# A timetable for the value and side rounds of an attention stage, with ten probability buffers and a swap of row halves shared by two steps

## The chip, the cores and the metric

The kernel runs on the eight cores of one Trainium2 chip, each with one of the eight sequences of the batch and with the same program. The metric is the device time of the slowest core in microseconds. The programmer writes the instruction streams of the five engines by hand, with semaphores between them: TensorE (PE) multiplies, VectorE (DVE) and ScalarE (ACT) work element by element, GpSimd (POOL) and SyncE (SP) issue transfers here. Each engine takes its instructions in the order written.

## The reference

One transformer layer on x of 8 x 2048 x 1024: pre-norm attention with 16 heads of 64, then a gated feed-forward part of width 4096.

```python
h = _layernorm(x)
q, k, v = einsum('bsd,hde->bhse', h, wq / wk / wv) + bq / bk / bv
scores = softmax(einsum('bhse,bhte->bhst', q, k) / 8)
att = einsum('bhst,bhte->bhse', scores, v)
x = x + att.transpose(0, 2, 1, 3).reshape(b, s, 1024) @ wo.T + bo
h = _layernorm(x)
h = silu(h @ w1.T * s1) * (h @ w2.T * s2)
h = gelu(h @ h1.T * sh1)
h = gelu(h @ h2.T * sh2)
x = x + h @ w3.T * s3
```

## The kernel before, in words

A core first normalizes its 2048 rows, transposes them, and projects what the first head pair needs (0 to 92 us). Then come the attention steps, which the change is about; then the bridge: the outer projections (L1077) for the second half of the rows and their LayerNorm; then the feed-forward part, where the large products run as seven products in place of eight (L1217).

**Steps.** Heads are taken in pairs j = 0 to 7, two heads on the two halves of the 128 rows of TensorE. A block is one pair and 512 queries; it has 16 steps, one for each 128 keys, and there are NB = 32 blocks, so NS = 512 steps. `units` orders the blocks in 16 units of 32 steps. In a step TensorE computes scores(it) (L546 to L565), two matmuls of 64 rows side by side, into one of two pairs of PSUM banks; ScalarE takes the exponential of both (L740) into one of the buffers of `pbuf`, as bfloat16; TensorE multiplies by the values, values(a, second) (L567 to L597). Scores of step it wait for the exponential of step it - 2, which frees their banks.

**Value rounds and the swap.** Two matmuls side by side make a round. A step's value product needs two rounds: in each, the upper and the lower half of the rows (keys) work for different heads, into banks 4 and 5, and in the second they are swapped. Both halves add into the same banks, so the second round of a step waits for the first by the semaphore `rnd`: a turn. The first round of step a uses the swap in which the second of step a - 1 ended, so there is one turn a step. A fixed table by c = it % 16 (L669 to L698) says which two value rounds follow which scores: usually the second of it - 3 and the first of it - 2. The second round's semaphore `att` lets the exponential of six steps later write the buffer.

**A block's end.** After 16 steps VectorE copies banks 4 and 5 to SBUF (keep_block, L895 to L900); only then may the next block's first value round start. SP gathers the two rows of denominators (den_rows, L427), VectorE inverts them (recip, L902), SP writes them to DRAM and reads them back to all partitions (den_rep, L434), VectorE multiplies (divide, L906) and puts the result where the block's queries were. These stand in the VectorE and SP programs at steps c = 2, at recip_at and at c = 8 of the next block but one.

**Side work.** The other TensorE work of this stage comes in `items`, in one order: "q" and "k" (projections of a later pair, half the rows at a time), "nq" and "nk" (sums of squares, whose maximum gives the shift of the exponential), "v" (values of pairs 4 to 7), "o" (output projection with residual and LayerNorm sums, first half of the rows), "l" (LayerNorm statistics). An item is 16 rounds (2 for norms, 4 full matmuls for the two "l") in banks 6 and 7, with its own swap after half of the rounds; the next item waits until VectorE has emptied the banks (finish, L913). The planner (L181 to L220) gives each step up to three or four side rounds, two on average (`pace`), and leaves steps free after an item. "o" items wait until block 23 is divided, and start at step o_not_before. Behind the last "l" come a Newton step (L758) and sixteen LayerNorm applications (ln_apply, L765; `ap_at`) on VectorE.

**Memory and transfers.** GpSimd's queue loads the weights of the side items, each behind the item that used the buffer last, then the residual tiles (xres_load, four buffers), and then the feed-forward weights: the first four tiles (wtile, L1113) early, as their slots lie where only the transposes of the start used the memory (`xt`).

## Time and profile before

| | us |
|---|---|
| median of 3 runs (2970.08 to 2972.56) | 2970.51 |
| the profiled execution | 2974.35 |
| its span on the slowest core, core 3 | 2972.8 |
| spans of the eight cores | 2948.9 to 2972.8 |
| TensorE busy / VectorE busy / ScalarE busy | 2831.9 / 1351.5 / 902.4 |
| exponentials of the attention steps, first to last start | 92.4 to 709.6 |

The profile is taken on the slowest core, in one execution; its times count from the start of the span. A matmul's row shows some 0.38 us of latency, while matmuls that follow each other start 0.215 us apart, so a stretch is read from the starts. "Idle before" is the time in which the engine stood still ahead of an instruction, with the one that ended it.

### The profile page before, as it was taken

How to read it: one execution, taken by the hardware profiler on the slowest of the kernel's cores; microseconds unless marked ns; L12 is line 12 of the kernel's file. 1: busy time of each engine (PE TensorE's matmuls, PEld its weight loads, DVE VectorE, ACT ScalarE, POOL GpSimd, SP SyncE). 2: the span in 40 equal slices, each digit the busy share in tenths (PEclk: the TensorE clock that was granted, in tenths of full speed). 3: DMA queues.
4: the chain of work that ended last, by engine and by line, in shares of the span. 5: the costliest groups of instructions: out<-in, count | busy, mean ns of one | idle time of the engine just before them, and what ended most of it. 6: DMA issues, size and time to landing. Idle time of an engine off the chain costs nothing.

```text
span 2972.8 us, 42624 instructions; the slowest of 8 cores (2948.9 to 2972.8 us)
## 1 busy us (share of the span) xinstructions
PE 2831.9 (95%) x15194; PEld 1301.8 (44%) x15194; DVE 1351.5 (45%) x1796; ACT 902.4 (30%) x980; POOL 178.9 (6%) x339
## 2 busy tenths in 40 slices
PE   4999989886999999999999999999999999999999
PEld 2444444442444444444444444444444444444444
DVE  5433334366744344446344455334333336444474
ACT  5699888884211111111111110111111111111100
POOL 0000000010111000000000000111000000000000
PEclk9999999998999999999999999999999999999999
DMA  7111122152675455556445477655444556555564
GB/s 166 16 23 27 25 35 41 44 118 63 123 130 77 69 100 101 101 101 147 97 96 96 96 170 188 104 78 75 78 96 96 97 100 145 101 102 102 101 159 130
DMA packets 107065, 283.47 MB, mean 95 GB/s; under 512 B 29168, under 2 KB 46704, under 8 KB 87152
## 3 DMA queue, kind: packets, MB, share of 16 engines
q0 software_dynamic: 47984, 202.20, 39.0%
q1 hardware_dynamic: 58880, 78.55, 9.1%
q8 instruction: 131, 2.15, 0.3%
q14 instruction: 70, 0.57, 0.1%
HBM read 439.63 MB, written 34.73 MB: 160 GB/s over the span
## 4 chain that ended last, share of the span: by engine, by line
PE 84%; DVE 5%; DMA 5%; issue 3%; ACT 2%; SPq 0%; DVEq 0%; ACTq 0%; POOLq 0%
PE ps_f L1217 55%; PE ps_f L1249 14%; PE ps_f L593 6%; PE ps_f L662 5%; PE ps_f L560 3%; ACT pbuf L740 2%; DMA mat<-bsp 1%; DMA xr<-xtm 1%; DMA raw<-w 1%; PE ps_f L506 1%; DVE sO L900 1%; DVE lnacc L144 1%; DMA rb<-dend 1%; PE ps_f L1077 1%; DVE sE L899 1%
## 5 line engine op out<-in xcount | busy, mean ns | idle before, releaser
L1217 PE MATMUL ps_f<-mat,wsum 128*128 128x512 bf16 x5760 | 1260.7, 380 | 12.7 <-DVE mat L1461 7.8
L1217 PEld LDWEIGHTS ps_f<-mat,wsum 128*128 128x128 bf16 x5760 | 563.9, 98 | 697.7 <-issue 22.6
L740 ACT ACTIVATE pbuf<-ps_f,cneg 128x1024 bf16<-128x1024 f32 x512 | 546.7, 1114 | 91.1 <-PE ps_f L560 84.9
L1217 PE MATMUL ps_f<-mat,raw 128*128 128x512 bf16 x2304 | 509.0, 379 | 0.0
L1249 PE MATMUL ps_f<-mat,raw 128*128 128x512 bf16 x2048 | 443.3, 379 | 3.8 <-DMA raw<-w 3.8
L593 PE MATMUL ps_f<-pbuf,v_sb 64*128 64x512 bf16 x2048 | 324.3, 382 | 39.5 <-DVE sO L900 37.6
L1217 PEld LDWEIGHTS ps_f<-mat,raw 128*128 128x128 bf16 x2304 | 225.5, 98 | 271.8 <-issue 0.2
L1249 PEld LDWEIGHTS ps_f<-mat,raw 128*128 128x128 bf16 x2048 | 199.9, 98 | 247.0 <-issue 7.0
L1524 DVE TENSOR_TENSOR c2buf<-ps_f,c2buf 128x512 f32<-128x512 f32 x72 | 49.8, 691 | 508.4 <-PE ps_f L1217 508.4
L1359 ACT ACTIVATE btile<-ps_f,sh_sb 128x512 bf16<-128x512 f32 x64 | 44.0, 687 | 599.4 <-PE ps_f L1217 599.4
L560 PE MATMUL ps_f<-q_sb,k_sb 64*128 64x512 bf16 x1024 | 205.2, 383 | 13.9 <-ACT pbuf L740 11.1
L593 PEld LDWEIGHTS ps_f<-pbuf,v_sb 64*128 64x128 bf16 x2048 | 122.1, 94 | 156.2 <-issue 98.4
L1333 ACT ACTIVATE silu<-ps_f,s_sb 128x1024 bf16<-128x1024 f32 x64 | 71.3, 1115 | 355.0 <-PE ps_f L1249 355.0
L1475 DVE TENSOR_TENSOR c1buf<-ps_f,c1buf 128x512 f32<-128x512 f32 x72 | 49.8, 691 | 219.9 <-PE ps_f L1217 219.9
L662 PE MATMUL ps_f<-xnh,wqk 64*128 64x512 bf16 x928 | 137.5, 378 | 1.3 <-DVE nmx L971 0.6
L1371 ACT ACTIVATE mat<-c2buf,sh_sb 128x512 bf16<-128x512 f32 x64 | 46.2, 722 | 290.8 <-DVE c2buf L1527 290.8
L1343 ACT ACTIVATE c1buf<-ps_f 128x512 f32<-128x512 f32 x72 | 43.0, 597 | 229.4 <-PE ps_f L1217 207.5
L1096 POOL DMA_DIRECT2D raw<-h x64 | 33.9, 529 | 1231.3 <-PE ps_f L1217 1169.8
L1374 ACT ACTIVATE mat<-c1buf,sh_sb 128x512 bf16<-128x512 f32 x64 | 46.2, 722 | 187.7 <-DVE c1buf L1545 187.7
L1542 DVE TENSOR_TENSOR c1buf<-ps_f,c1buf 128x512 f32<-128x512 f32 x72 | 49.8, 691 | 113.8 <-PE ps_f L1217 113.8
L560 PEld LDWEIGHTS ps_f<-q_sb,k_sb 64*128 64x128 bf16 x1024 | 60.8, 94 | 92.3 <-issue 59.5
L1362 ACT ACTIVATE btile<-ps_f,sh_sb 128x512 bf16<-128x512 f32 x64 | 44.0, 687 | 170.7 <-PE ps_f L1217 170.7
(146 smaller groups left out, 1807.7 us busy)
## 6 DMA issues: line engine op xcount, KB each, us to landing
raw<-h POOLq DMA_DIRECT2D x128, 1024.0 KB, 11.0
raw<-w POOLq DMA_DIRECT2D x128, 256.0 KB, 3.8
raw<-w POOLq DMA_DIRECT2D x16, 1024.0 KB, 12.6
bsp<-btile SPq DMA_DIRECT2D x60, 256.0 KB, 12.1
mat<-bsp SPq DMA_DIRECT2D x8, 1920.0 KB, 13.4
xr<-xtm SPq DMA_DIRECT2D x16, 512.0 KB, 11.4
rb<-dend SPq DMA_DIRECT2D x64, 128.0 KB, 4.7
xres<-xst POOLq DMA_DIRECT2D x32, 256.0 KB, 5.1
```

Of the source, the lines that this page charges most:

```text
L560: ins = t.matmul(pbank(2 * (it % 2) + hh), k_sb[p0:p0 + 64, j * S + c * 128: j * S + (c + 1) * 128], q_sb[p0:p0 + 64, j * S + qb * 512: j ...
L593: ins = t.matmul(pbank(4 + hh), v_sb[p0:p0 + 64, o:o + 128], pbuf[p0:p0 + 64, (a % 6) * 1024 + hh * 512:(a % 6) * 1024 + (hh + 1) * 512], ...
L662: ins = t.matmul(pbank(6 + u), lhs, rhs, start=(k == 0 and not second), stop=(k == nr - 1 and second))
L740: sc.activation(pbuf[:, (it % 6) * 1024:(it % 6 + 1) * 1024], ps_f[:, (it % 2) * 1024:(it % 2 + 1) * 1024], AF.Exp, bias=cneg[:, u:u + 1]) ...
L1217: ins = t.matmul(dst, wt[:, k * 128:(k + 1) * 128], mat[:, k * 512:(k + 1) * 512], start=(start and k == 0), stop=(k == NP - 1), skip_grou ...
L1249: ins = t.matmul(half(c, second)[:, nn * 512:(nn + 1) * 512], wt[:, k * 128:(k + 1) * 128], xn[hf][:, k * 1024 + nn * 512: k * 1024 + (nn ...
L1333: sc.activation(silu_t[c % 2], half(c, 0), AF.Silu, scale=s1_sb[:, m:m + 1]).then_inc(sem["silu"], 1)
L1371: sc.activation(mats[nxt["B22"]][:, i * 512:(i + 1) * 512], c2buf, AF.Gelu, scale=ssb[:, i + NP:i + NP + 1]).then_inc(sem["b22"], 1)
L1374: sc.activation(mats[nxt["B11"]][:, i * 512:(i + 1) * 512], c1buf, AF.Gelu, scale=ssb[:, i:i + 1]).then_inc(sem["b11"], 1)
L1475: v.tensor_add(c1buf, bank(g, "Z"), c1buf).then_inc(sem["s"], 1)
L1524: v.tensor_add(c2buf, bank(g, "W"), c2buf).then_inc(sem["ca"], 1)
L1542: v.tensor_sub(c1buf, bank(g, "X"), c1buf).then_inc(sem["cb"], 1)
```

## The change

The ring of probability buffers goes from six to ten, down into the memory of `xt`. Value rounds come in groups of four: first rounds of steps a and a + 1, then second rounds of both, and the swap alternates from group to group; one turn serves two steps. The planner is new: it walks through the steps with an estimated clock counted in rounds (an exponential each 4.7 rounds, or 5.3 from the "o" items on; values ready 5.85 rounds behind the exponential's start; 2.1 rounds for a turn; times for evictions), and puts a value round or a side round wherever one is ready, side rounds first unless the values are five steps late. In a step the program issues the scores, the value rounds put ahead of any side round (`v_lead`), the side rounds, and the other value rounds (`v_rest`). Block copies, denominators, reciprocals and divides take their steps from the table (`end_at`, `recip_at`, `div_at`); "o" items may start five steps earlier; the LayerNorm applications are spread over 24 steps instead of 16. The first four feed-forward weight tiles now wait for the last value round, and residual tiles 16 to 19 are issued ahead of them.

```diff
--- before.py
+++ after.py
...
-    pbuf = at("pbuf", 147456, 6144, BF16)
+    pbuf = at("pbuf", 139264, 10240, BF16)
...
-        o_not_before = 25 * TC + 10
-        def recip_at(I):
-            return 7 if I == NB - 1 else 10
-        pace = 2.0
+        o_not_before = 25 * TC + 5
+        RING = 10
+        def value_round(q):
+            return 4 * (q // 4) // 2 + q % 2, q % 4 // 2
...
+        def item_rounds(x):
+            return {"l": 0, "nq": 1, "nk": 1}.get(items[x][0], KD)
+        def value_ready():
+            if st["q"] >= 2 * NS:
+                return None
+            a, second = value_round(st["q"])
+            I, c = a // TC, a % TC
+            if a >= len(pexp):
+                return None
+            if second:
+                return st["turn"] + 2.1 if a % 2 == 0 else st["t"]
+            ready = pexp[a] + 5.85
+            if c == 0 and I:
+                ready = max(ready, copied[I - 1])
+            if I == 16:
+                if ("v", c // 2) not in clean:
+                    return None
+                ready = max(ready, clean[("v", c // 2)])
+            return ready
+        def side_ready(s):
+            if st["x"] >= len(items):
+                return None
+            item = items[st["x"]]
...
+            if st["r"] == 0:
+                ready = st["banks"]
+                if kind in ("nq", "nk"):
+                    ready = max(ready, squared[(kind[1],) + item[1:]])
+                elif kind == "o" and s < o_not_before:
+                    return None
+                elif kind == "l":
+                    ready = max(ready, st["vfree"] + 0.5)
+                return ready
+            return st["half"] + 2.3 if st["r"] == item_rounds(st["x"]) else st["t"]
+        def put_value(s):
+            a, second = value_round(st["q"])
+            st["t"] = max(st["t"], value_ready())
+            if not second:
+                st["turn"] = st["t"]
+            elif a % TC == TC - 1:
+                st["vfree"] = max(st["vfree"], st["t"] + 2.55) + 6.0
+                copied[a // TC] = st["vfree"] + 0.7
+                end_at[a // TC] = s
+                if not side[s]:
+                    end_leads.add(a // TC)
+            (v_rest if side[s] else v_lead)[s] += 1
+            st["q"] += 1
+            st["t"] += 1
+        def put_side(s):
+            x, item = st["x"], items[st["x"]]
+            kind, nr = item[0], item_rounds(x)
+            st["t"] = max(st["t"], side_ready(s))
+            side[s].append((x, st["r"]))
+            if st["r"] == nr - 1:
+                st["half"] = st["t"]
+            st["t"] += 6 if kind == "l" else 1
+            st["r"] += 1
+            if st["r"] >= 2 * nr:
+                begin = max(st["vfree"], st["t"] + 1.4)
+                evict, more = {"q": (6.6, 4.0), "k": (6.6, 4.0), "v": (6.1, 0.0), "o": (6.7, 21.8),
+                               "l": (10.0, 6.5)}.get(kind, (5.7, 2.0))
+                st["banks"] = clean[item] = begin + evict + 1.2
+                st["vfree"] = begin + evict + more
+                squared[item] = begin + evict + 4.8
+                done[s].append(x)
+                done_at[item] = s
+                st["x"] += 1
+                st["r"] = 0
+        for s in range(NS):
+            if s and s % 32 == 0:
+                j, h = units[s // 32]
+                need = [("q", j, h), ("nq", j, h)] + ([("k", j, 0), ("k", j, 1), ("nk", j, 0),
+                                                       ("nk", j, 1)] if j else [])
+                while any(y not in done_at for y in need):
+                    v, w = value_ready(), side_ready(s - 1)
+                    if v is None or w <= max(v, st["t"] + 0.3):
+                        put_side(s - 1)
+                    else:
+                        put_value(s - 1)
+                st["t"] = max([st["t"]] + [clean[y] for y in need])
+            step = 4.7 if s < o_not_before else 5.3
+            if s >= 2:
+                st["t"] = max(st["t"], pexp[s - 2] + 5.85)
+            pexp.append(max(st["t"] + 2.6, pexp[s - 1] + step if s else 0))
+            st["t"] += 1
+            while st["q"] // 4 * 2 < s - RING + 2:
+                put_value(s)
+            limit = pexp[s - 1] + 6.75 if s else 0
+            while st["t"] + 1 <= limit:
+                v, w = value_ready(), side_ready(s)
+                v_ok = v is not None and v <= st["t"] + 0.3
+                w_ok = w is not None and w <= st["t"] + 0.3
+                late = s - st["q"] // 4 * 2 >= 5
+                if v_ok and (late or not w_ok):
+                    put_value(s)
+                elif w_ok:
+                    put_side(s)
+                else:
+                    later = [y for y in (v, w) if y is not None and y > st["t"]]
+                    if not later or min(later) + 1 > limit:
+                        break
+                    st["t"] = min(later)
+        assert st["x"] == len(items)
+        end_at[NB - 1] = NS
+        recip_at = {I: end_at[I] + (6 if I in (23, NB - 2) else 8) for I in range(NB - 1)}
+        div_at = {I: min(end_at[I] + (15 if I == 23 else 22), NS - 1) for I in range(NB - 1)}
+        div_at[NB - 2] = NS - 1
+        assert div_at[23] < o_not_before
+        assert all(div_at[I - 2] < end_at[I] for I in range(2, NB))
...
-                assert all(done_at[y] + 4 <= 32 * u for y in need), (u, need)
+                assert all(done_at[y] < 32 * u for y in need), (u, need)
         it_ln = done_at[("l", 1)] + 6
-        ap_at = {it_ln + 2 + x: (x // 2, x % 2) for x in range(16)}
+        ap_at = {it_ln + 2 + 3 * x // 2: (x // 2, x % 2) for x in range(16)}
...
-                        I, c = it // TC, it % TC
-                        if c == 2 and I >= 1:
-                            den_rows(I - 1)
+                        for I in range(NB - 1):
+                            if end_at[I] == it:
+                                den_rows(I)
...
-                        if c == recip_at(I) and I >= 1:
-                            den_rep(I - 1)
+                        for I in range(NB - 1):
+                            if recip_at[I] == it:
+                                den_rep(I)
...
-                    def values(a, second):
-                        if not 0 <= a < NS:
-                            return
+                    def values(q):
+                        a, second = value_round(q)
...
-                            if c == 0 and j == 4:
-                                t.wait_ge(sem["vone"], 2)
-                                t.wait_ge(sem["pf"], pf_before[idx_of[("v", 7)] + 1])
-                        else:
-                            t.wait_ge(sem["rnd"], a + 1)
-                        swap = (a % 2) ^ (1 if second else 0)
+                            if I == 16:
+                                if c == 0:
+                                    t.wait_ge(sem["vone"], 2)
+                                t.wait_ge(sem["pf"], pf_before[idx_of[("v", c // 2)] + 1])
+                        elif a % 2 == 0:
+                            t.wait_ge(sem["rnd"], a + 2)
+                        swap = (a // 2 % 2) ^ second
...
-                                pbuf[p0:p0 + 64, (a % 6) * 1024 + hh * 512:(a % 6) * 1024 + (hh + 1) * 512],
-                                start=(c == 0 and not second), stop=(c == TC - 1 and second))
+                                pbuf[p0:p0 + 64, (a % RING) * 1024 + hh * 512:(a % RING) * 1024 + (hh + 1) * 512],
+                                start=(c == 0 and not second), stop=(c == TC - 1 and second == 1))
...
+                    q = 0
                     for it in range(NS):
-                        c = it % TC
-                        for x, r in side_pre[it]:
-                            side_round(x, r)
                         scores(it)
-                        if c == 2:
-                            values(it - 3, True)
...
-                            values(it - 2, False)
+                        for _ in range(v_lead[it]):
+                            values(q)
+                            q += 1
                         for x, r in side[it]:
                             side_round(x, r)
-                        if c == 9:
-                            values(it - 3, True)
-                            values(it - 2, False)
-                    values(NS - 3, True)
-                    values(NS - 2, False)
-                    values(NS - 2, True)
-                    values(NS - 1, False)
-                    values(NS - 1, True)
+                        for _ in range(v_rest[it]):
+                            values(q)
+                            q += 1
+                    while q < 2 * NS:
+                        values(q)
+                        q += 1
...
-                        if it >= 6:
-                            sc.wait_ge(sem["att"], it - 5)
+                        if it >= RING:
+                            sc.wait_ge(sem["att"], it - RING + 1)
...
-                        I, c = it // TC, it % TC
-                        if c == 8 and I >= 2:
-                            divide(I - 2)
-                        if c == 2 and I >= 1:
-                            keep_block(I - 1)
+                        for I in range(NB - 1):
+                            if div_at[I] == it:
+                                divide(I)
+                        for I in range(NB - 1):
+                            if end_at[I] == it and I in end_leads:
+                                keep_block(I)
                         for x in done[it]:
                             finish(x)
-                        if c == recip_at(I) and I >= 1:
-                            recip(I - 1)
-                        if I == NB - 1 and c == TC - 1:
-                            divide(I - 1)
+                        for I in range(NB - 1):
+                            if end_at[I] == it and I not in end_leads:
+                                keep_block(I)
+                        for I in range(NB - 1):
+                            if recip_at[I] == it:
+                                recip(I)
...
                         if hf == 0:
-                            g.wait_ge(sem["t"], TC)
+                            for x in range(16, 20):
+                                xres_load(g, x)
+                            g.wait_ge(sem["att"], NS)
                         for q in range(4):
                             wtile(hf, hf * 4 * NP + q)
                         if hf == 0:
-                            for x in range(16, 32):
+                            for x in range(20, 32):
                                 xres_load(g, x)
```

## Rows read from the trace of the kernel before

**Rows 1.** Busy line of the page: busy us, share of span, instructions.
```profile
PE 2831.9 (95%) x15194; PEld 1301.8 (44%) x15194; DVE 1351.5 (45%) x1796; ACT 902.4 (30%) x980; POOL 178.9 (6%) x339
```

**Rows 2.** Windows by stage: busy us and instructions of each engine, clock, DMA.
```profile
core 3: us, PE busy (x) PEld busy (x) DVE busy (x) ACT busy (x) POOL busy (x), PEclk, DMA share, GB/s
...
92.30:571.50 479.20, 436.52 (x3722) 215.10 (x3720) 181.01 (x278) 433.31 (x406) 13.75 (x26) 0.99 0.19 29
571.50:712.00 140.50, 117.43 (x914) 54.60 (x913) 82.38 (x130) 115.25 (x109) 10.76 (x20) 0.93 0.35 82
712.00:760.40 48.40, 33.77 (x133) 14.21 (x133) 36.10 (x60) 10.46 (x16) 6.45 (x12) 0.82 0.51 147
760.40:2972.80 2212.40, 2190.89 (x10117) 989.99 (x10115) 997.67 (x1203) 305.39 (x402) 142.09 (x268) 1.00 0.55 108
```

**Rows 3.** Timeline of TensorE in steady steps: start, us, operation [idle before <- releaser].
```profile
572.45 0.39 PE L560 MATMUL ps_f<-q_sb,k_sb 64*128 64x512 bf16 x2 [0.21 <-ACT pbuf L740]
...
573.46 0.39 PE L560 MATMUL ps_f<-q_sb,k_sb 64*128 64x512 bf16 x2 [0.18 <-ACT pbuf L740]
...
574.46 0.39 PE L560 MATMUL ps_f<-q_sb,k_sb 64*128 64x512 bf16 x2 [0.18 <-ACT pbuf L740]
...
577.30 0.40 PE L560 MATMUL ps_f<-q_sb,k_sb 64*128 64x512 bf16 x2
...
578.60 0.40 PE L560 MATMUL ps_f<-q_sb,k_sb 64*128 64x512 bf16 x2
...
579.67 0.40 PE L560 MATMUL ps_f<-q_sb,k_sb 64*128 64x512 bf16 x2
```

**Rows 4.** Waits of TensorE in the first attention window: total us, times, longest.
```profile
PE ps_f L593 <- DVE sO L900: 22.8, 24, 2.8
PE ps_f L662 <- DVE nmx L971: 5.9, 9, 1.4
PE ps_f L560 <- ACT pbuf L740: 4.0, 18, 0.4
```

**Rows 5.** Waits of TensorE in the second attention window.
```profile
PE ps_f L593 <- DVE sO L900: 14.8, 6, 5.0
```

**Rows 6.** DMA issues of the page's part 6: KB each, median us to landing.
```profile
raw<-w POOLq DMA_DIRECT2D x128, 256.0 KB, 3.8
...
rb<-dend SPq DMA_DIRECT2D x64, 128.0 KB, 4.7
```

**Rows 7.** Timeline of TensorE from the last value rounds to the outer projections.
```profile
709.13 2.73 PE L593 MATMUL ps_f<-pbuf,v_sb 64*128 64x512 bf16 x14
717.65 15.38 PE L1077 MATMUL ps_f<-q_sb,wo_sb 128*128 128x512 bf16 x64 [5.79 <-DVE q_sb L911]
742.01 11.66 PE L1077 MATMUL ps_f<-q_sb,wo_sb 128*128 128x512 bf16 x40 [8.98 <-DVE q_sb L911]
```

**Rows 8.** Instructions of line L662, output projections: ns, first and last start.
```profile
L662 PE MATMUL ps_f<-q_sb,wo_sb x256: 372/376/627, 576.7 to 661.4; 64*128 64x512 bf16 x128
```

**Rows 9.** Timeline of ScalarE, the LayerNorm logarithm.
```profile
686.63 1.09 ACT L745 ACTIVATE lnv<-lnv 128x1024 f32<-128x1024 f32 x1
```

**Rows 10.** Timeline of VectorE: block 17, an eviction, the copy of block 31.
```profile
435.90 0.68 DVE L900 COPY sO<-ps_f 128x512 f32<-128x512 f32 x1
...
449.70 0.20 DVE L904 RECIPROCAL rden<-den 128x8 f32<-128x8 f32 x1
...
462.79 0.68 DVE L910 TENSOR_TENSOR q_sb<-sE,rb 64x512 bf16<-64x512 f32 x1 [0.50 <-DMA rb<-dend]
...
661.97 1.41 DVE L942 SCALAR_TENSOR_TENSOR x2a<-ps_f,bo_sb,xres 128x512 f32<-128x512 f32 x2 [2.65 <-PE ps_f L662]
...
720.94 0.68 DVE L900 COPY sO<-ps_f 128x512 f32<-128x512 f32 x1
```

**Rows 11.** Chain of waits at the bridge, its two last transfers: start, us, what.
```profile
725.08 3.69 DMA dend<-rden
...
729.40 10.97 DMA rb<-dend
```

More of the change, by code:

```diff
@@ L174, in build_nc @@
         pf_before = [sum(1 for y in items[:x] if y[0] != "o") for x in range(len(items) + 1)]
[L175 to L181 removed]
+        o_not_before = 25 * TC + 5
+        RING = 10
+        def value_round(q):
+            return 4 * (q // 4) // 2 + q % 2, q % 4 // 2
         side = [[] for _ in range(NS)]
[L184 removed]
+        v_lead = [0] * NS
+        v_rest = [0] * NS
@@ new lines, in build_nc @@
+        end_at = {}
+        end_leads = set()
+        clean = {}
+        squared = {}
+        copied = {}
+        pexp = []
+        st = {"t": 0.0, "q": 0, "turn": 0.0, "x": 0, "r": 0, "half": 0.0, "banks": 0.0, "vfree": 0.0}
+        def item_rounds(x):
[17 more added lines that the diff above has]
+            return ready
```

53 lines of the change are left out of this document (4 added, 49 removed).

## The prediction

> **What bounds the kernel now.** I read the busy line of the page first: TensorE is busy for 95% of the span, so what this change saves has to come out of the other 5%, 141 us [rows 1]. The windows by stage say where that is [rows 2]. The two windows of the attention steps, 92.3 to 712 us, hold 42.7 and 23.1 us of idle TensorE, the bridge from there to the feed-forward part (712 to 760.4) holds 14.6; the 2212 us behind it hold 21.5, and the diff touches nothing there. In the attention windows ScalarE is nearly as busy as TensorE, and neither is full: two engines that take turns in waiting.
>
> The floors of the 512 steps come from steady steps of the TensorE timeline [rows 3]. A step without side work (scores and two value rounds, three rounds) starts 1.00 to 1.01 us after the last, held by the exponentials ("ACT pbuf"): ScalarE's beat. A step of five rounds takes 1.07 us (578.60 to 579.67), one of six 1.30 (577.30 to 578.60): 0.215 us a round, TensorE's beat. A round is two matmuls on the two row halves, side by side.
>
> First window: 3722 matmuls [rows 2] = 1861 rounds x 0.215 = 400 us for TensorE; 406 exponentials x 1.00 = 406 for ScalarE; it took 479.2. Second window: 914 matmuls, 8 of them the slow ones of the LayerNorm sums, so 453 rounds = 97 us, against 107 us for 107 exponentials (109 instructions with Ln and Exp); it took 140.5. Above the higher floor stand 73 and 33 us, and these 106 us are what the timetable can touch. The waits name some of it: value rounds at a block's start stand behind the copies of the last block ("DVE sO L900"), 22.8 us in 24 waits and 14.8 in 6 [rows 4, 5], with the next scores queued behind them. The rest is unevenness (steps of six rounds at TensorE's 1.30, steps of three at ScalarE's 1.00 in which TensorE has 0.36 us to spare) and the turns.
>
> **The change, part by part.** *Timetable of rounds.* No round is added or removed, 2314 before and after, and no shape changes. Side rounds go first, value rounds fill the gaps of the side items and take over when they are five steps late. In the first window 650 side rounds (37 projections x 16 + 29 norms x 2) are placed at the 4.7 rounds a step that the table allows, less scores and two value rounds: 1.7 a step, 382 steps. Such a step is TensorE's, 4.7 x 0.215 = 1.01 us: 386 us, and the 24 steps left have no side work: 24. Floor 410, a gain of 69. Not all of it comes. Waits stay: bounds are nothing, and all of the excess but the copy waits, 73 - 23 = 50 us. TensorE's other waits in this window, behind ScalarE and side evictions, are 5.9 and 4.0 us and smaller ones [rows 4], some 15 in all; I take 25, nearer to these rows than to the end. First window 435, gain 44.
>
> Side items run ahead of need: 34 of their rounds are needed by step 32 and 88 by step 64, where 54 and 109 are placed; so the forced rounds ahead of a new unit, and the finer waits at block 16, are taken at nothing. Weights too: a projection's buffer is refilled several items ahead, and a load of its size lands in 3.8 us [rows 6].
>
> *Swap of row halves shared by two steps.* Turns go from 512 to 256. At the end of attention seven value rounds with three turns run bare: 2.73 us = 0.39 for the last + three plain steps of 0.22 + three turns [rows 7], so a turn is (2.73 - 0.39 - 0.66)/3 = 0.56 us, 0.34 more than a plain round. The table gives the partner 2.1 rounds (0.45 us), about 0.1 us short: 256 x 0.1 = 26 us if nothing else covers, nothing if two other rounds lie between. It is inside the 25 above. The new wait (for the second of the two steps) has the next scores queued behind it, as the old one had.
>
> *Ten probability buffers.* The exponential waits for values of ten steps back instead of six. The buffers' worth is that values may lie behind at a block change while side rounds and scores go on. Of the 37.6 us of copy waits I leave some 8; this is counted in the two windows.
>
> *Output projections and LayerNorm.* The eight "o" items may start at step 405 instead of 410, at 5.3 rounds a step: 128 rounds at 2.3 a step = 56 steps of 5.3 x 0.215 = 1.14 us = 64 us, before 85 (576.7 to 661.4 [rows 8]). The 51 steps left run at 1.00, with Ln and Exp on ScalarE at 1.1 us each [rows 9]: 53. Floor 117. VectorE needs 1.4 us for an item's two evictions [rows 10] and six passes of half that for its sums, 5.6 us, under the 8 that it has, but the block copies still queue behind it: of the second window's 14.8 us I leave 8. Second window 125, gain 15 (bounds 117, and 135 if those waits and 3 us more stay). TensorE's clock, granted at 0.93 there and 0.99 in the first window [rows 2], falls from 2.4 to 1.2 GHz around stalls; with fewer stalls up to 7% of 140 us comes back, inside these bounds.
>
> *Denominators, reciprocals and divides, moved by step.* VectorE and SP issue the same instructions in another order. A divide stands 22 steps, some 22.5 us, behind its block's copy. In a slow case the broadcast landed 26.9 us behind the copy (435.90 to 462.79), 0.5 us after VectorE wanted it [rows 10]; there the reciprocal alone was 13.8 us behind the copy, where the new table has 8 steps. Taken at nothing; without that cover, rival 2.
>
> *The bridge.* The last value round ends at 711.9; TensorE starts the outer projections at 717.65 and their second half at 742.01, both held by VectorE [rows 7]: sixteen LayerNorm applications stood in front, so the copy of block 31 ran at 720.94, 9 us late [rows 10]. Now the projections end some 25 steps earlier and the applications are spread over 24 steps: they are through. What is late next is divide 30: its reciprocal comes 6 steps behind block 30, some 8 us before the last value round; transfers of 3.7 and 4.7 us [rows 6, 11], their issues (2 us) and 1.4 of divide follow, so it ends some 4 us behind that round, and the copy of block 31 with it. The chain is 5 to 6 us shorter. The first four weight tiles, issued early and waited for by nobody, move behind the last value round, because their slots now lie under the ring: four issues on POOL ahead of the residual loads, 4 x 3.8 us of landing [rows 6]. Their reader is over 30 us away; they cost by company alone, beside the chain's small transfers. Bounds of the bridge: 12 us gained if the last broadcast takes its median 4.7 us instead of 10.97 [rows 6, 11], 9 lost if all 15 us of the tiles come in front of it. Value: 6 gained.
>
> The last broadcast ran beside residual loads and stores and took 6 us more than the median. The Trainium skill ("Trainium Kernel Development and Optimization", Key Constraints) states that transfers issued from SP, ACT and POOL all run on the same 16 DMA engines and interleave. The trace agrees, with 10.97 against 4.7 us; by that rule the tiles speak against this change, as rival 5.
>
> **Sum.** 44 + 15 + 6 = 65 us off the profiled execution's 2974.35 (span 2972.8 and 1.55 around it): 2909. That execution lay 3.8 above the median of the runs, 2970.51, so 2905.
>
> **The rivals.** (1) *Everything covers.* The windows come down to 410 and 117, the bridge gains 12: 69 + 23 + 12 = 104, so 2867. For it: the table's length of an output item's eviction, 6.7 rounds or 1.43 us, is near what the trace shows, 1.41 [rows 10]. Against: the order is fixed, and each microsecond by which VectorE is late stops TensorE.
> (2) *Slower: the divides come too early.* VectorE waits at a divide for the broadcast; behind it stand the evictions that free the side banks, behind those TensorE's next side round and the scores. Price: the 4.4 us by which the slow landing misses 22.5, at 31 blocks, 136 us: 3041. The sign turns from 2.1 us a block on, with broadcasts that land 24.6 us behind the copy; most now need 8 + 3.7 + 4.7 + 2, some 18.5, so it is unlikely.
> (3) *Short estimates.* Each turn costs its 0.1 us, 74 side items wait 0.3 us for their banks, a divide of 1.4 us that the table doesn't know is in the way in half of 31 blocks: 26 + 22 + 22 = 70 in place of 25 + 8, 37 less, and the bridge gains nothing: 22 gained, 2948.
> (4) *It doesn't do what it says.* The waits move from the value rounds to the scores and the sum stays: 2970.
> (5) *The tiles stand in the chain.* All 15 us of them delay the last broadcast; the bridge loses 9: 50 gained, 2920.
>
> **How the numbers follow.** Forecast 0.45 (own range 2885 to 2928), rival 1 0.20, rival 3 0.18, rival 5 0.08, rival 2 0.05, rival 4 0.04. The range goes from rival 1 nearly to rival 3: 2866 to 2946. Faster by over 0.2% (6 us, about what a measurement of this kernel can tell from no change): forecast and rivals 1, 3 and 5, 0.91. Rival 4 gives 0.03 to no change and 0.01 to slower, with rival 2 0.06.
>
> **What would show it.** First exponential to last value round: 620 us before, 560 expected, 527 by rival 1, 600 by rival 3. Waits of value rounds for "DVE sO" under 10 us. Steady steps near 1.01 us in place of 1.00, 1.07 and 1.30. From the last value round to the second half of the outer projections 24 us in place of 30. Behind the bridge 2212 us within 3. I am wrong if the attention windows stay above 600 us, if VectorE waits over 30 us for broadcasts, or if the feed-forward part changes.

## Result: 2955.7 us, a quarter of the gain that was forecast

The changed kernel took 2955.66 us (median of 5) beside 2971.51 us of the kernel before on the same chip; the ratio is 0.9937 (95% interval 0.991 to 0.9964). It is faster, as forecast, but 2955.66 lies outside the range 2866 to 2946. Now and then an execution is disturbed on one die; ratios and the medians of the experiments leave such executions out.

The profiled execution took 2953.7 us, its span is 2952.1. Its busy line, beside [rows 1]:

```profile
PE 2843.0 (96%) x15194; PEld 1289.9 (44%) x15194; DVE 1351.6 (46%) x1796; ACT 892.2 (30%) x980; POOL 178.9 (6%) x339
```

The windows by stage, cut at the same points as [rows 2]:

```profile
core 6: us, PE busy (x) PEld busy (x) DVE busy (x) ACT busy (x) POOL busy (x), PEclk, DMA share, GB/s
92.00:566.60 474.60, 444.21 (x3726) 207.67 (x3726) 181.19 (x278) 421.77 (x406) 13.76 (x26) 0.98 0.19 30
566.60:702.00 135.40, 119.01 (x912) 50.81 (x907) 90.07 (x141) 116.76 (x109) 8.62 (x16) 0.95 0.30 77
702.00:746.60 44.60, 35.46 (x133) 14.59 (x134) 28.52 (x48) 10.72 (x16) 8.60 (x16) 0.85 0.66 183
746.60:2952.10 2205.50, 2189.95 (x10117) 988.56 (x10115) 997.40 (x1202) 304.98 (x402) 142.12 (x268) 1.00 0.55 108
```

Against [rows 2] the first attention window gained 4.6 us (forecast 44), the second 5.1 (15), the bridge 3.8 (6), and the feed-forward part 6.9 (nothing), with 0.3 at the start: 20.7. The 6.9 are hardly the change's: each profile is read on its slowest core, and cores differ. Behind the bridge the eight cores took 2201 to 2212 us in the profiled execution before and 2202 to 2206 after, with medians of 2204.6 and 2202.6 (from the first feed-forward product to the end, in each core's timeline); the spans of the cores went from 2948.9 to 2972.8 us before and go from 2932.6 to 2952.1 now.

So the question is the attention stage, and its measure here is "the exponentials": start of the first to start of the last. They took 617.2 us before and 607.5 after (medians over the cores 616 and 605.7). From the first exponential to the end of the last value round it is 610 us, where the prediction expected 560 and called itself wrong above 600.

TensorE's waits in the attention windows of the changed kernel, beside [rows 4, 5] (total us, times, longest):

```profile
PE ps_f L653 <- ACT pbuf L818: 9.6, 26, 0.6
PE ps_f L687 <- DVE sO L978: 7.2, 6, 4.6
PE ps_f L756 <- DVE v_sb L1010: 5.0, 3, 1.7
PE ps_f L756 <- DVE nmx L1049: 4.6, 5, 1.6
PE ps_f L756 <- DVE q_sb L1002: 4.0, 3, 1.8
```

The copy waits fell from 37.6 us to 7.2, as forecast. But ScalarE's timeline has new holes (the bracket is its idle time ahead of the exponentials):

```profile
96.16 34.47 ACT L818 ACTIVATE pbuf<-ps_f,cneg 128x1024 bf16<-128x1024 f32 x33 [0.39 <-PE ps_f L653]
...
233.94 11.59 ACT L818 ACTIVATE pbuf<-ps_f,cneg 128x1024 bf16<-128x1024 f32 x11 [7.21 <-PE ps_f L653]
...
309.03 3.13 ACT L818 ACTIVATE pbuf<-ps_f,cneg 128x1024 bf16<-128x1024 f32 x3 [7.76 <-PE ps_f L653]
...
384.18 11.67 ACT L818 ACTIVATE pbuf<-ps_f,cneg 128x1024 bf16<-128x1024 f32 x11 [7.77 <-PE ps_f L653]
430.56 33.80 ACT L818 ACTIVATE pbuf<-ps_f,cneg 128x1024 bf16<-128x1024 f32 x32 [12.41 <-PE ps_f L653]
466.95 13.67 ACT L818 ACTIVATE pbuf<-ps_f,cneg 128x1024 bf16<-128x1024 f32 x13 [2.59 <-DVE cneg L924]
...
510.65 62.22 ACT L818 ACTIVATE pbuf<-ps_f,cneg 128x1024 bf16<-128x1024 f32 x59 [9.84 <-PE ps_f L653]
...
685.87 1.11 ACT L818 ACTIVATE pbuf<-ps_f,cneg 128x1024 bf16<-128x1024 f32 x1 [4.76 <-PE ps_f L653]
```

Behind the first row, a steady stretch, six rows with a hole stand ahead of steps 128, 192, 256, 288, 320 and 352, each the first step of a unit: 47.6 us together. The last row is step 500. Between the holes the view lists almost no idle ScalarE, yet a step takes about 1.04 us (33 exponentials in 34.47 us), where steps that ScalarE alone sets take 1.00 [rows 3]: short waits that the view doesn't list. What happens in the longest hole, all engines in order of time:

```profile
418.33 1.90 PE L756 MATMUL ps_f<-xnh,wqk 64*128 64x512 bf16 x16
420.35 1.41 DVE L1002 TENSOR_SCALAR q_sb<-ps_f,bqs 128x512 bf16<-128x512 f32 x2 [4.59 <-PE ps_f L756]
421.93 0.69 DVE L910 TENSOR_TENSOR q2b<-q_sb 128x1024 bf16<-128x1024 bf16 x1 [0.17 <-DVE q_sb L1002]
...
423.05 1.22 DVE L1049 TENSOR_REDUCE nmx<-ps_f 128x1 f32<-128x1024 f32 x1 [0.43 <-PE ps_f L756]
...
424.53 1.37 PE L756 MATMUL ps_f<-q2b,ones_bf 64*128 64x512 bf16 x4 [1.58 <-DVE nmx L1049]
425.67 4.31 PE L687 MATMUL ps_f<-pbuf,v_sb 64*128 64x512 bf16 x16
426.01 1.23 DVE L1049 TENSOR_REDUCE nmx<-ps_f 128x1 f32<-128x1024 f32 x1 [1.47 <-PE ps_f L756]
427.41 0.21 DVE L924 TENSOR_SCALAR cneg<-nmx,kmx 128x1 f32<-128x1 f32 x1 [0.18 <-DVE nmx L1049]
429.75 1.09 PE L653 MATMUL ps_f<-q_sb,k_sb 64*128 64x512 bf16 x4
```

The second half of a projection, its eviction, square, norm rounds, maximum, and the next norm follow one another with no scores between: the table's loop "while any(y not in done_at ...)" places what the new unit needs ahead of its first scores. These are the forced rounds, and such a hole is a forced wait. At the end eight value rounds still stand in front, 4.31 us, where eight plain rounds take 1.9 at 0.215 from start to start. Part of that is two swaps, and part is TensorE's clock: it was granted at 1.00 from 418 to 424 us, where TensorE was busy for 2.87 of 6 us, and at 0.50 (the 1.2 GHz level) from 424.05 to 430.88. In four of the six holes the clock fell like this, for 20.5 us in all, or 10 us of work at full clock; the mean of the first window went from 0.99 to 0.98.

The bridge's chain, beside [rows 11] (start, us, what):

```profile
704.01 10.32 DMA den<-sO
...
715.07 3.84 DMA dend<-rden
...
719.54 6.80 DMA rb<-dend
```

The outer projections start 0.1 us behind the last value round (5.8 before, [rows 7]), but a transfer of 2 KB with a median of 2.1 us took 10.32. That is the slowest core; on the eight cores it took 3.5 to 10.3.

### The profile page after: what moved, and what is told of

The parts are those of the page before. It is cut to its first block, busy times and chain, and to the rows that moved or that the text cites. A ratio compares the mean times of both kernels' runs of the same rounds, so it can differ in the third digit from the quotient of the medians.

```text
span 2952.1 us, 42373 instructions; the slowest of 8 cores (2932.6 to 2952.1 us)
## 1 busy us (share of the span) xinstructions
PE 2843.0 (96%) x15194; PEld 1289.9 (44%) x15194; DVE 1351.6 (46%) x1796; ACT 892.2 (30%) x980; POOL 178.9 (6%) x339
## 4 chain that ended last, share of the span: by engine, by line
PE 89%; ACT 3%; DMA 3%; issue 2%; DVE 2%; SPq 0%; ACTq 0%; DVEq 0%; POOLq 0%
PE ps_f L1301 58%; PE ps_f L1333 14%; PE ps_f L687 7%; PE ps_f L756 5%; ACT pbuf L818 3%; PE ps_f L653 3%; DMA xr<-xtm 1%; PE ps_f L599 1%; DMA raw<-w 1%; DMA mat<-bsp 1%; PE ps_f L1159 1%; DMA bsp<-btile 0%; DMA den<-sO 0%; DVE lnacc L144 0%; PE ps_f L585 0%
## 5 line engine op out<-in xcount | busy, mean ns | idle before, releaser
L818 ACT ACTIVATE pbuf<-ps_f,cneg 128x1024 bf16<-128x1024 f32 x512 | 536.6, 1113 | 91.3 <-PE ps_f L653 83.2
L687 PE MATMUL ps_f<-pbuf,v_sb 64*128 64x512 bf16 x2048 | 338.9, 389 | 18.4 <-DVE sO L978 7.2
L687 PEld LDWEIGHTS ps_f<-pbuf,v_sb 64*128 64x128 bf16 x2048 | 110.2, 95 | 163.4 <-issue 117.3
L1178 POOL DMA_DIRECT2D raw<-h x64 | 33.9, 529 | 1227.6 <-PE ps_f L1301 1166.1
```

Of the source, the lines that this page charges most:

```text
L687: ins = t.matmul(pbank(4 + hh), v_sb[p0:p0 + 64, o:o + 128], pbuf[p0:p0 + 64, (a % RING) * 1024 + hh * 512:(a % RING) * 1024 + (hh + 1) * ...
L818: sc.activation(pbuf[:, (it % RING) * 1024:(it % RING + 1) * 1024], ps_f[:, (it % 2) * 1024:(it % 2 + 1) * 1024], AF.Exp, bias=cneg[:, u:u ...
```

## Experiments

The first question is whether the gain went into the forced rounds ahead of units (theory A), or whether these only collect work that TensorE must do anyway (theory B); later expectations have an A and a B of their own. The times in us of exponentials are those of the slowest core; they and the medians stand beside 607.5 us of exponentials and 2953.7 us for the changed kernel. The ratios are to the kernel before on the same chip. Three dots mark what is left out of an edit.

**Limit of rounds in a step, lateness, weight tiles.**

```
-            limit = pexp[s - 1] + 6.75 if s else 0
+            limit = pexp[s - 1] + 7.60 if s else 0          # e1, e4
...
-                late = s - st["q"] // 4 * 2 >= 5
+                late = s - st["q"] // 4 * 2 >= 3            # e2
...
-                            for x in range(16, 20):         # e3, e4; the rest of these loads behind
+                            for x in range(16, 26):
                                 xres_load(g, x)
                             g.wait_ge(sem["att"], NS)
+                            g.wait_ge(sem["dc"], 32 * NB)
...
```

e1: 

> The timetable's limit for rounds in one step is 7.60 instead of 6.75 rounds behind the exponential before; all else is the changed kernel (2955.66 us, 607.5 us from the first to the last exponential, of it 54 us in six waits of ScalarE ahead of steps 128, 192, 256, 288, 320 and 352). Theory A: these waits are the gain that did not come: the rounds of a coming unit are not ahead of need, so they are forced in front of it. With the limit at 7.60 the table itself has no such wait (its own sum falls by 14.7 us), so the six waits together fall under 12 us, some 20 us of TensorE work that lay in them moves into steps that get longer, and 12 to 20 us are gained: 588 to 596 us of exponentials, 2936 to 2944 us. Theory B: the waits only collect work that TensorE must do at some time, so the steps get longer by what the waits lose: 604 to 611 us, 2952 to 2959 us.

Measured: 582.4 us, ratio 0.9867 (0.9836 to 0.9898), 2931.5 us. ScalarE's waits for scores, in the changed kernel and in e1 (us, times, longest; the longest is the one ahead of the very first step in both):

```profile
ACT pbuf L818 <- PE ps_f L653: 83.2, 37, 21.4
```

```profile
ACT pbuf L818 <- PE ps_f L653: 42.9, 45, 21.4
```

The holes are gone, and 25 us are gained, more than A's most. B falls. The 25 us are not the forced rounds alone: TensorE's clock stays at 1.00 through e1's first window, and e1's order exposes fewer swaps (below).

e2: 

> The changed kernel with value rounds preferred to side rounds when 3 steps late instead of 5: the table then has side rounds later still, nine forced waits ahead of units instead of six, and its own sum is 20 us longer. Theory A (forced waits cost their time): 622 to 632 us of exponentials, 2970 to 2980 us. Theory B (they only collect work that must be done anyway): 604 to 611 us, 2952 to 2959 us.

Measured: 620.1 us, ratio 1.0009 (0.9994 to 1.0025), 2972.7: A by the time, 2 us short of A's range in the exponentials. ScalarE's waits for scores grew from 83.2 us to 96.7, about what the stage lost.

e3: 

> The changed kernel with the first four weight tiles of the feed-forward part loaded behind the transfers of the last block's divisors instead of at the end of the last value round, and six residual loads ahead of them instead of none. Theory A: the transfer of the sums took 10.32 us beside these tiles and 2.05 us without them before, and the chain sums, reciprocal, spread, division, second half of the outer projections sets the bridge; without the tiles it takes 2 to 3 us, the second half starts 18 to 20 us behind the last value round instead of 26, and 5 to 8 us are gained: 2947 to 2951 us. Theory B: the tiles now come too late for the first feed-forward products, or the transfer was long for another reason: no gain or a loss, 2953 to 2962 us.

Measured: 602.2 us, ratio 0.9959 (0.9939 to 0.9978), 2955.8: no gain in time. The edit leaves the order of the attention steps alone, so the 5 us of exponentials are scatter: over the cores of the changed kernel they take 601.0 to 607.5 us. The chain of e3:

```profile
698.02 2.02 DMA den<-sO
700.78 3.71 DMA dend<-rden
705.12 9.76 DMA rb<-dend
718.93 13.36 DMA xres<-xst
```

Without the tiles the sums landed in 2.02 us (2.0 to 2.2 on all eight cores), and the second half started 20.8 us behind the last value round (716.53, 695.78) instead of 26.1. A was right on the cause and wrong on its worth: the spread and the residual loads became the long ones (VectorE then waited 7.75 us for one), and the tiles came late for the feed-forward part. Its median over the cores is 2210.6 us here, 8 more than in the changed kernel, and it waits for tiles longer than there (0.9 us):

```profile
PE ps_f L1334 <- DMA raw<-w: 5.5, 4, 3.6
```

e4: 

> Both edits, limit 7.60 and the four weight tiles behind the divisors' transfers. Theory A: the two gains lie in different stretches and add up: 2929 to 2938 us. Theory B of both: 2950 to 2960 us. If only the table's edit works, 2936 to 2944 us; if only the tiles', 2946 to 2951 us.

Measured: 582.1 us, ratio 0.9883 (0.9866 to 0.990), 2936.3: the limit's gain alone, and not more than e1.

**The LayerNorm pieces and the copy of block 30** (with limit 7.60).

```
-        ap_at = {it_ln + 2 + 3 * x // 2: (x // 2, x % 2) for x in range(16)}
+        ap_steps = [it_ln + 2, it_ln + 3, it_ln + 5, it_ln + 6] + [end_at[NB - 2] + 1 + 3 * x // 2 for x in range(8)]
+        ap_at = {s: (x // 2, x % 2) for x, s in enumerate(ap_steps)}
...
                         unit(x)
+                        if x in (0, 2):
+                            for y in (12 + x, 13 + x):
+                                ln_apply(v, 0, y // 2, y % 2, y, sem["xn0"])
```

> Limit 7.60 (2934.39 us, 582.4 us of exponentials), and of the sixteen LayerNorm pieces of the first half only four stand ahead of the copy of block 30, eight behind it, and four in the bridge (two behind the first outer eviction, two behind the third). Theory A: ScalarE's longest wait left, 6.1 us ahead of step 500, is the copy of block 30 that stands behind eight pieces on VectorE; it falls under 2 us, the exponentials take 576 to 579 us, and the whole 2928 to 2931 us. Theory B: TensorE, not the copy, is late there, or the pieces in the bridge lengthen its chain by what the step gains: 2933 to 2938 us.

Measured: 575.9 us, ratio 0.9848 (0.983 to 0.9866), 2924.0. ScalarE's rows ahead of step 500, in e1 and here:

```profile
662.81 1.11 ACT L818 ACTIVATE pbuf<-ps_f,cneg 128x1024 bf16<-128x1024 f32 x1 [6.08 <-PE ps_f L653]
```

```profile
655.39 12.21 ACT L820 ACTIVATE pbuf<-ps_f,cneg 128x1024 bf16<-128x1024 f32 x12 [0.84 <-PE ps_f L655]
```

A: 6.5 us of exponentials over e1, all of it behind the first window.

**Parts undone in the timetable.**

```
-        RING = 10                                   # e6: 6, old place; e8: 8
+        RING = 6
...
-            return 4 * (q // 4) // 2 + q % 2, q % 4 // 2   # e7, f4: a swap for each step
+            return q // 2, q % 2
...
-                        elif a % 2 == 0:
-                            t.wait_ge(sem["rnd"], a + 2)
-                        swap = (a // 2 % 2) ^ second
+                        else:
+                            t.wait_ge(sem["rnd"], a + 1)
+                        swap = (a % 2) ^ second
```

e6: 

> The timetable with six probability buffers instead of ten, at their old place, with the limit (7.40) and the lateness (4 steps) that make its own sum smallest for six: 561.6 us, where ten buffers and 7.60 have 550.0. The first four weight tiles are loaded at the start again, as six buffers allow. Theory A, the buffers carry part of the gain: 592 to 602 us of exponentials instead of 582, forced waits at steps 256, 288 and 352 again. Theory B, the table alone does it: 580 to 586 us. For the bridge: if the bytes in it set its length, a megabyte less shortens it from 43 to 37 to 40 us; if not, it stays. By A with a shorter bridge 2940 to 2950 us, by B with a shorter bridge 2926 to 2933 us.

Measured: 598.7 us, ratio 0.9912 (0.990 to 0.9925), 2944.7. A: with six buffers forced waits stay even at the limit and lateness that suit this table best. The bridge had a median over the cores of 37 us, 42.5 in e1: with a megabyte less to move in it, it is 5 us shorter.

e7: 

> The timetable with a swap of row halves for each step, as before the change, with the limit (7.70) that makes its own sum smallest for that: 558.7 us instead of 550.0. Theory A, the table knows the price of a swap (a delay of the second round that other rounds fill mostly): 589 to 596 us of exponentials instead of 582, 2941 to 2949 us. Theory B, every swap costs TensorE 0.11 us that nothing fills, 256 more of them 28 us: 606 to 614 us, 2958 to 2968 us. Theory C, other rounds lie between and the swap is free: 580 to 585 us, 2930 to 2937 us.

Measured: 615.2 us; 2962.9 and 2964.8 in two runs. B, a little over its range: 33 us more than e1 for 256 more swaps (the limit, 7.70, differs too).

e8: 

> The timetable with limit 7.60 and eight probability buffers, two of the four weight tiles loaded at the start again; its own sum is 553.1 us. If ten buffers are worth something over eight: 585 to 592 us of exponentials; if eight do: 580 to 585 us. If the bytes of the bridge set its length, half a megabyte less shortens it by 1 to 3 us. Together 2930 to 2938 us with eight enough and a shorter bridge, 2936 to 2946 us otherwise.

Measured: 583.5 us, ratio 0.9866 (0.985 to 0.9881), 2930.4; the bridge's median is 38.6. Eight buffers are enough.

f4: 

> The change with one part undone: a swap of row halves for each step again, the limit at 6.75 as in the change. Its own sum is 567.5 us instead of 564.7. Theory A, each swap costs TensorE 0.11 to 0.13 us that nothing fills, 256 more of them 28 to 33 us, of which ScalarE's slack hides little: 628 to 642 us of exponentials instead of 607.5, 2974 to 2990 us, so not faster than the kernel before. Theory B, the table's own sum is right: 607 to 613 us, 2953 to 2961 us.

Measured: 636.8 us, ratio 1.0038 (0.9991 to 1.0086). A: the change without the shared swap isn't faster than the kernel before. Its exponentials even take 19.6 us more than there, so the new order with these constants is a loss that the shared swap makes good.

**One part alone in the kernel before.** Value rounds in pairs (f1), the ring of ten (f2):

```
-                            values(it - 3, True)             # f1, and so for each place of values()
-                            values(it - 2, False)
+                        lo = 2 * it - 8 if 4 <= c <= 9 else 2 * it - 6
+                        if c != 3:
+                            values(lo)
+                            values(lo + 1)
-    pbuf = at("pbuf", 147456, 6144, BF16)                    # f2
+    pbuf = at("pbuf", 139264, 10240, BF16)
```

f1: 

> The kernel before with one part of the change alone: two steps share a swap of row halves (value rounds in pairs of one kind by step, at most one step later than they were); its six buffers, the old places of the side rounds and everything else stay. With a swap for each step the timetable took 615 us of exponentials instead of 582 (33 us for 256 swaps, 0.13 us each). Theory A, that price is TensorE's wherever the rounds stand: 585 to 603 us of exponentials instead of 617, 2940 to 2957 us, so this part alone is worth all of the change's 16 us or more. Theory B, in the old placement TensorE has idle time beside the exponentials that covers swaps: 608 to 618 us, 2962 to 2972 us. Theory C, values that come a step later hold up exponentials that have six buffers only: over 620 us, over 2973 us.

Measured: 604.7 us, ratio 0.9954 (0.9913 to 0.9994). Between A and B: 12.5 us of exponentials, less than the 33 in the timetable, since the old placement mostly had other rounds between the two of a swap (counted below); yet about as much as the whole change got, 9.7.

f2: 

> The kernel before with ten probability buffers instead of six alone (the four weight tiles wait for the last value round then, as in the change, because the ring covers their place). Theory A, in the old placement values are at most four steps behind, so no exponential waits for a buffer: 614 to 619 us of exponentials; the tiles in the bridge cost 0 to 6 us; 2968 to 2978 us. Theory B, the buffers carry part of the gain by themselves: 600 to 610 us, 2955 to 2965 us.

Measured: 617.6 us, ratio 0.9977 (0.9933 to 1.002). A: alone the buffers do nothing. The four tiles stand in the bridge here, as in the change, and its median is 44.2 us, where it was 44.4 without them.

**The price of a swap.** A swap stands bare where the value round that waits comes directly behind the one that it waits for. In the changed kernel's TensorE rows:

```profile
356.08 0.61 PE L687 MATMUL ps_f<-pbuf,v_sb 64*128 64x512 bf16 x4
...
356.51 0.40 PE L756 MATMUL ps_f<-xnh,wqk 64*128 64x512 bf16 x2
...
356.84 0.39 PE L687 MATMUL ps_f<-pbuf,v_sb 64*128 64x512 bf16 x2
...
366.32 1.15 PE L687 MATMUL ps_f<-pbuf,v_sb 64*128 64x512 bf16 x6
```

Two rounds, one side round 0.215 us on, and then the swapped value round 0.33 us later; in the last row three rounds take 1.15 - 0.39 = 0.76 us to the start of the third: 0.215 and a bare 0.545. Over five traces, 95 to 500 us, a late start of 0.50 to 0.60 us is found nearly only where two value rounds stand side by side, one of 0.29 to 0.35 nearly only where one round lies between (66 of 81 with one side round, in the changed kernel), and with two or more the start is at 0.215. So the round behind a swap starts at the earliest some 0.545 us, 2.5 rounds, behind the one before it; the table says 2.1. By the change's own order 65 of 256 swaps stand bare and 150 have one round between: an estimate of 65 x 0.335 + 150 x 0.112 = 39 us (e1 33, e7 73, f4 78).

Counted in the traces over both attention windows, such late starts are 93 in the kernel before (13 bare, 80 with one round between) and 190 in the changed one (52 and 138); in f1 they are 39 (2 and 37). At these prices that is 13, 33 and 5 us. The change halved the turns and doubled the ones that cost, because its order seldom leaves two rounds between.

```
-                return st["turn"] + 2.1 if a % 2 == 0 else st["t"]
+                return st["turn"] + 2.6 if a % 2 == 0 else st["t"]    # g1, limit 7.80, late 4, pieces clear
+                return st["turn"] + 2.53 if a % 2 == 0 else st["t"]   # g2, limit 7.50, late 4, pieces clear; g3: alone
```

g1: 

> The table without long forced waits and with the LayerNorm pieces clear of the copy of block 30 (575.9 us of exponentials, 2924 us), now with the turn at 2.6 rounds instead of 2.1, lateness 4 and limit 7.80: of 256 turns 28 stand bare, 77 with one round between, where there were 42 and 166. At 0.335 and 0.112 us each 18 us of turns instead of 33. Theory A, that price is right: the exponentials lose 8 to 14 us (three forced waits of 2.7 us come back): 562 to 569 us, 2910 to 2918 us. Theory B, the lost time only moves to ScalarE's beat or other waits: 573 to 580 us, 2921 to 2930 us.

Measured: 562.2 us, ratio 0.9833 (0.9778 to 0.9889), 2914.2.

g2: 

> The same with the turn at 2.53 rounds, lateness 4 and limit 7.50: 28 turns bare and 79 with one round between, 18 us; forced waits of 2.7 and 5.9 us at steps 288 and 320. Theory A: 560 to 569 us of exponentials, 2908 to 2918 us. Theory B: 573 to 580 us, 2921 to 2930 us.

Measured: 562.1 us, ratio 0.9809 (0.9794 to 0.9825), 2913.8: A in both, and g2 beats both kernels. Its windows (core 2, same columns), cut as above:

```profile
92.50:531.60 439.10, 425.17 (x3730) 209.74 (x3730) 181.11 (x278) 426.25 (x406) 13.81 (x26) 1.00 0.22 32
531.60:657.10 125.50, 111.33 (x908) 50.31 (x902) 83.71 (x131) 115.20 (x109) 8.64 (x16) 1.00 0.35 82
657.10:702.90 45.80, 33.43 (x129) 14.27 (x133) 34.15 (x57) 10.11 (x15) 8.62 (x16) 0.81 0.76 183
```

g3: 

> The change with the turn at 2.53 rounds instead of 2.1 and nothing else: 44 turns bare and 70 with one round between instead of 65 and 150, 23 us instead of 39; its forced waits stay (39 us by the table, 41 before). Theory A, turns cost TensorE's time: between the forced waits ScalarE runs back to back in four of five steps and gains nothing, so only the waits and the last hundred steps get shorter: 5 to 12 us less than 607.5 us of exponentials, 2942 to 2951 us. Theory B, no change: 604 to 611 us, 2951 to 2959 us.

Measured: 586.0 us, ratio 0.9891 (0.9874 to 0.9909), 2939.5. A in kind and too small in size: one number of the table gives 21 us of exponentials and 14 us of time. The holes stay (74.8 us of ScalarE's waits for scores, 83.2 in the changed kernel), and the units without a hole come down from 33.4 to 33.9 us for 32 steps to 32.4 to 33.5 (steps 32 to 384): A took these steps for ScalarE's, but short waits for TensorE were in them.

A version with eight buffers, limit 7.50, lateness 6 and the pieces clear (582.1 us, ratio 0.9892, 0.9833 to 0.9952) gave nothing over e1; its expectation, 576 to 580 us, was missed, and no run says why.

## Why the prediction was wrong

**The step that failed** is the sentence "Side items run ahead of need: 34 of their rounds are needed by step 32 and 88 by step 64, where 54 and 109 are placed; so the forced rounds ahead of a new unit, and the finer waits at block 16, are taken at nothing." Only the first two units were looked at, at a pace of 1.7 rounds a step, which would have been enough for every unit. Counted in the change's own order, 52 and 100 are placed by then, and 180 by step 126 (1.42 a step; 1.7 would give 216), where step 128 needs 192; 454 by step 286, where 470 are needed. The pace failed because an item holds its banks through eviction and norm: with these holds at nothing the same planner places 213 by step 126. With the limit at 7.60 the order places 1.80 a step, 229 ahead of step 128, and 25 us come (e1), part of them TensorE's clock.

**A term mis-sized:** the swaps. The text had the bare price right (0.34 over a plain round, from [rows 7]), but counted only the 0.1 us by which the table is short, 26 us at most, and put it inside the 25 us of other waits. The floor that it adds to holds plain rounds alone, so all of the 0.34 stands above it. By count the swaps are a term of 33 to 39 us, because one round between doesn't cover a swap. What they cost the stage shows where they change: 256 more take 29 us (f4) or 33 (e7), and the right price in the table gives 21 (g3). The Trainium skill ("TensorEngine Tiling (Array Packing)", Restrictions and Gotchas) says that different row tiles can't access the same PSUM bank at the same time and that software must keep them apart. No run here lets them meet; the rows give the price of the wait by which this kernel keeps them apart, 0.545 us from start to start.

Together the corrections account for most of what was missing: the exponentials go from 607.5 to 582.4 us with the limit (e1), to 575.9 with the pieces clear (e5) and to 562.1 with the swap's price and a new limit and lateness (g2). The shares depend on the order, since the swap's price alone gives 21.5.

**The second window:** "the block copies still queue behind it: of the second window's 14.8 us I leave 8" was right in size (6.6 us of TensorE's copy waits there); ScalarE's 4.76 us hole ahead of step 500 is that, and e5 takes it away. The window still took 135.4 us for 125: the eight "o" items took 64 steps and 78 us (565.8 to 643.6, first to last start), where the sum had 56 steps and 64 us, so 2.0 rounds a step came in place of 2.3. In g2 they still take 74 us, with 2.3 us of copy waits in place of the 8, so its 125.5 us meet the forecast by another sum. The clock that was to come back came back in part there (0.93 to 0.95) and was lost in the first window (0.99 to 0.98); with the holes small or gone it is 1.00 in both (g2).

**What held.** The stage can run at nearly the forecast times. With the swap priced at what the rows show, fewer forced waits and the pieces clear, the windows take 439.1 and 125.5 us, where the forecast said 435 and 125 (479.2 and 140.5 before). That is another kernel's result, tuned with the changed kernel's traces in hand, and no credit to the forecast of this one. The forecast was of the timetable that the change describes, not of the one that its constants produce, and that one could be had by carrying out its table by hand: its own sum has the holes, 38 us of them (six steps of 44.1 us together, less a beat each).

**The bridge.** The forecast's 6 us came as 3.8 (3.4 by the medians over the cores), and the 24 us from the last value round to the second half came as 26.1 (22.8 by the median). Divide 30 ended with the last value round, not 4 us behind it; on the slowest core the chain lost 8 us at another transfer than rival 5 named, the sums. The Trainium skill ("Trainium Kernel Development and Optimization", Key Constraints) has transfers of all issuing queues interleave on the same 16 DMA engines; 10.32 us beside the tiles and 2.02 without agree. But taking the tiles out of the chain gave nothing (e3). Whether the bytes in the bridge set its length stays open: e6 and e8 are 5 and 4 us shorter than e1, but versions with the same bytes differ as much (medians of 39.6 us in f4, 42.5 in e1, 44.6 in e2), and putting the tiles into the bridge of the kernel before left its median as it was (f2).

**The rivals.** Rival 3, short estimates, was nearest in time, 2948, and right that swaps cost more than was forecast; that it came so near is luck, as it has no forced rounds and its divides in the way are not in the trace, as rival 2's are not: VectorE waited 4.7 us for broadcasts. Rival 4's picture, waits that move from the value rounds to the scores, is what the holes look like, for another reason.

## What to carry to other kernels

An order that a planner writes should be read as it comes out, not as its rules read: count, for each deadline, what is needed and what is placed ahead of it, to the last deadline. Price a planner's constants (here the swap, 2.1 rounds for 2.5) from start-to-start times in the trace, by what lies between; one such number took 21 us off the exponentials, where the whole change had taken 10. Halving a count (turns) gains nothing if the new order exposes more of those that are left: count the ones that cost. Parts that do nothing alone (ten buffers) can be what lets another part work.

## What the runs showed of the hardware

Two value rounds with a swap between them, kept apart by this kernel's wait, start 0.545 us apart at the least, where any other two start 0.215 us apart; one round between hides part of it, two hide all. A transfer of 2 KB took 3.5 to 10.3 us on the eight cores beside four of 256 KB, and 2.0 to 2.2 where these came later (e3). In four of the holes, where TensorE stood still between short pieces of work, its granted clock fell from 1.00 (2.4 GHz) to 0.50 (1.2 GHz), for 20.5 us in all; e1, without the holes, had 1.00 over that window. The same instructions behind the bridge differ by up to 11 us between the cores of one chip in one execution.
